# A graph-network kernel on one core: the first running sum of each build step placed ahead of the one-hots

## The diff under test

The running sum 0 of a step is issued ahead of the step's first two source one-hots, and ahead of the wait for the one-hot buffers; each of the sums 1 to 4 moves up by two one-hots with it. Sums 5 and 6 and all else stay where they were.

```diff
--- before.py
+++ after.py
@@ -1080,18 +1080,18 @@
                         last = V.tensor_scalar(o[:, b % 2, k * P:(k + 1) * P], iotab[:], column[:, bass.ds(n * AT + k, 1)], None, ALU.is_equal)
                         if o is b_oD and k == AT - 1:
                             last.then_inc(S("bl_oh"), 1)
+                running(0)
                 if n is not None:
                     wait_count(dve, S("bl_mm"), (n - 1) * 2 if not isinstance(n, int) or n > 1 else 0)
-                for k in range(3):
-                    hot(b_oS, slm, 2 * k)
-                    hot(b_oS, slm, 2 * k + 1)
+                for k in range(1, 4):
+                    hot(b_oS, slm, 2 * k - 2)
+                    hot(b_oS, slm, 2 * k - 1)
                     running(k)
                 hot(b_oS, slm, 6)
                 hot(b_oD, dlm, 0)
-                running(3)
+                running(4)
                 hot(b_oD, dlm, 1)
                 hot(b_oD, dlm, 2)
-                running(4)
                 if x is not None:
                     dve.wait_ge(S(f"l0_row{b % 2}"), (2 * i + b // 2 + 1) * 16)
                     wait_count(dve, S("l0_g"), x - 1)
```

## What the kernel has to compute

```python
# layer 0
out = x @ root + bias
for r in range(12):
    mask = edge_type == r
    num = segment_sum(where(mask[:, None], x[src], 0.0), dst, num_segments=N)
    cnt = segment_sum(mask.astype(x.dtype), dst, num_segments=N)
    out = out + (num / maximum(cnt, 1.0)[:, None]) @ W[r]
x = layernorm(x + relu(out))
# layers 1 to 3 use sums over edges, both ways
agg = x + segment_sum(x[src], dst, num_segments=N)      # A x
agg_t = x + segment_sum(x[dst], src, num_segments=N)    # A^T x
```

## The kernel as it stood

| | before |
|---|---|
| time, median of 3 runs | 5874.83 us (5873.17 to 5876.19) |
| the profiled execution: time, span | 5876.19 us, 5874.5 us |
| VectorE (DVE) busy | 3784.6 us, 64% |
| TensorE (PE) busy | 3703.6 us, 63% |
| GpSimd (POOL) busy | 2807.4 us, 48% |
| ScalarE (ACT) busy | 978.5 us, 17% |
| running sums | 1,407, the first at 1302.7 us, the last at 2493.5 us |

### Profiler output for the unedited kernel

One profiled execution on the slowest core, in us unless ns is written; L12 is line 12 of the kernel. 1 busy time (PEld: TensorE's weight loads), 2 busy tenths in 40 slices (PEclk: granted clock), 3 DMA queues, 4 the chain that ended last, 5 costly groups with the idle time before them and its releaser, 6 DMA issues. The chain is left out here.

```text
span 5874.5 us, 124784 instructions
## 1 busy us (share of the span) xinstructions
PE 3703.6 (63%) x25719; PEld 2410.9 (41%) x25720; DVE 3784.6 (64%) x15337; ACT 978.5 (17%) x2602; POOL 2807.4 (48%) x3351
## 2 busy tenths in 40 slices
PE   3655555555555555569177777576777778567766
PEld 1434343334444444433155555424555544222222
DVE  8866666679999999945355555425666654432332
ACT  1000000011111111100022222203444420000000
POOL 0677777746666666627877777402333310000000
PEclk9999999999999999979577677787898975588888
DMA  1111111154444444547288888864666655266856
GB/s 39 33 29 33 29 33 29 36 128 123 122 122 122 122 122 123 115 86 267 59 256 261 261 262 263 179 273 123 193 194 191 194 155 121 69 279 279 323 244 249
DMA packets 900117, 902.10 MB, mean 154 GB/s; under 512 B 333618, under 2 KB 802546, under 8 KB 899697
## 3 DMA queue, kind: packets, MB, share of 16 engines
q1 hardware_dynamic: 589292, 684.66, 37.0%
q0 software_dynamic: 92464, 100.07, 8.1%
q10 hardware_dynamic: 218240, 115.91, 6.7%
HBM read 642.18 MB, written 257.97 MB: 153 GB/s over the span
## 5 line engine op out<-in xcount | busy, mean ns | idle before, releaser
L589 POOL DMA_INDIRECT F<-p_d,srci x832 | 828.4, 996 | 221.7 <-issue 190.8
L543 POOL DMA_INDIRECT slots<-small x782 | 808.1, 1033 | 231.6 <-issue 231.6
L580 POOL DMA_INDIRECT F<-y_d,NR x832 | 796.5, 957 | 222.3 <-issue 191.4
L1812 PE MATMUL ps<-WK,xb 128*128 128x512 bf16 (+3 forms) x2100 | 520.2, 375 | 117.7 <-DVE rest L1206 45.0
L1756 PE MATMUL ps<-WK 128*128 128x64 f32 x1664 | 408.5, 427 | 136.9 <-issue 123.8
L1680 PE MATMUL ps<-WK 25*128 25x25 f32 x1564 | 342.3, 384 | 237.0 <-DVE WK L893 237.0
L1075 DVE SCALAR_TENSOR_TENSOR WK<-WK,ps 128x128 f32<-128x128 f32 x1407 | 477.3, 339 | 5.4 <-DMA A_sd<-WK 4.6
L1966 PE MATMUL ps<-F,WK 128*128 128x64 bf16 x4224 | 406.0, 221 | 85.7 <-DVE WK L1057 37.5
L1680 PEld LDWEIGHTS ps<-WK 25*128 25x128 f32 x1564 | 336.9, 327 | 262.1 <-DVE WK L893 134.4
L1737 PE MATMUL ps<-WK 128*128 128x128 bf16 x1407 | 186.1, 310 | 400.3 <-DVE WK L1080 400.3
L597 POOL TENSOR_TENSOR WK<-WK 128x256 bf16<-128x256 f32 x208 | 148.9, 716 | 601.1 <-ACT WK L1558 601.0
(11 more groups left out here) (385 smaller groups left out, 7593.3 us busy)
## 6 DMA issues: line engine op xcount, KB each, us to landing
WK<-A_sd SPq DMA_DIRECT2D x125, 832.0 KB, 7.8
WK<-A_sd SPq DMA_DIRECT2D x125, 768.0 KB, 7.7
WK<-dlrow_d SPq DMA_DIRECT2D x624, 128.0 KB
A_sd<-WK SPq DMA_DIRECT2D x804, 64.0 KB
WK<-A_ds SPq DMA_DIRECT2D x50, 832.0 KB, 7.8
h_d<-WK ACTq DMA_DIRECT2D x208, 192.0 KB
WK<-h_d SPq DMA_DIRECT2D x208, 192.0 KB, 3.6
g_d<-WK POOLq DMA_DIRECT2D x208, 192.0 KB
```

The lines of the kernel that those rows point to most:

```text
L543: nc.gpsimd.indirect_dma_start(out=slots, out_offset=bass.IndirectOffsetOnAxis(ap=idx[0:lanes, b, k:k + 1], axis=0), in_=rec[0:lanes, b, k ...
L580: nc.gpsimd.indirect_dma_start(out=l_y[:, n % 4, k, :], out_offset=None, in_=table, in_offset=bass.IndirectOffsetOnAxis(ap=yidx[:, n * H + ...
L589: nc.gpsimd.indirect_dma_start(out=pgr[:, n % 3, k, :], out_offset=None, in_=p_d, in_offset=bass.IndirectOffsetOnAxis(ap=srci[:, n * H + k ...
L1812: last = nc.tensor.matmul(ps[0:rows, c, 0:c_w], lhs, rows_in[:, j % 5, c_at - at:c_at - at + c_w], start=begin, stop=end)
```

## Measured

Slower: a run takes 0.83% more time than it did.

| | before | after |
|---|---|---|
| time, median of 4 runs each | 5874.19 us (5873.17 to 5876.19) | 5923.53 us (5920.96 to 5926.10) |
| ratio | | 1.0083 (95% interval 1.0070 to 1.0096) |
| the profiled execution: time, span | 5876.19 us, 5874.5 us | 5934.07 us, 5932.4 us |
| first to last running sum of the build stage | 1190.8 us | 1238.1 us |
| one step, mean of some 80 steps between 1500 and 1980 us | 5.914 us | 6.149 us |

The change made the kernel slower by 0.8%, 49 us. In the two profiled executions the build stage is longer by 47.3 us, which is 201 steps times 0.235 us. The profiled execution of the kernel after is 10.5 us above its median, and 57.9 us longer than that of the kernel before; of the rest, 11.8 us lie behind the stage (3381.0 to 3392.8 us), where the two kernels do the same.

A forecast was written before the change was run, and what follows sets the result against it. VectorE was taken to bound the build stage: 0.12 us more a step, less up to 0.06 given back, leaves 0.06 to 0.12 us times 201, 12 to 24 us. Forecast 5894 us, slower by 0.3%, range 5872 to 5928.

The forecast's parts named there:

- That VectorE limits the build stage, so that every added interval counts in full: Build stage, 201 steps: VectorE idle only 5.4 us before 1,407 running sums, so no slack and added time is on the path.
- That the sum must now wait for the copy just ahead: Step start: sum 0 reads b_same; with the two one-hots between them gone, it must wait for the copy itself.
- That this wait costs 0.03 us behind the copy's end, 0.12 us a step: Copy to sum 0: start 0.16 + 0.03 = 0.19 us after the copy's start instead of 0.07, 0.12 us more every step.
- That 0.06 us come back, as the first pair of one-hots falls from 0.38 to 0.32 us: First one-hot pair with its sum: 0.64 us against 0.58 for the next; perhaps those 0.06 us of waits pass behind the copy.
- That a reordering changes only the intervals at which an instruction waits: VectorE in the build stage: instructions overlap by start, so only start-to-start intervals with a wait can change; no work is removed.
- The rival that the product of TensorE comes too late: Sum 0 needs the fourth product, over near 2201.05 ahead of 2201.30; if later, a few tens of us more; no chance given.
- That the sums' earlier block writes release nothing that matters: Block writes and what follows move 0.3 us earlier in a step; no engine at the limit waits for them.

## Review

### Why the direction of the prediction was right and its size was too small

The main cause of the measured outcome, 49 us slower, is a row of semaphore waits on VectorE that the change left uncovered. The first running sum of a step reads b_same, and its four waits (copy of b_same, product, previous sum, write of its buffer) are taken one by one by the sequencer, with the copy's first. So the other three begin only when the copy is done: the sum starts 0.300 us behind the copy's end. With two one-hots in between all but 0.055 us of this was hidden; with the sum right behind the copy, it is idle time in nearly every one of the 201 steps. With the copy's semaphore tested last, and nothing else changed, the sum starts 0.055 us behind the copy's end, the step falls from 6.149 to 5.944 us, and the ratio to the kernel before from 1.0083 to 1.0009. So of the 0.403 us that came in between the copy and the sum, 0.25 are the order of the waits; the 0.15 us left are the copy itself and the one wait for it.

- **That VectorE limits the build stage, so that every added interval counts in full: right.** The stage grew by 47.3 us between the profiled executions, 201 x 0.235 us is 47 us, and the kernel's median grew by 49 us.
- **That the sum must now wait for the copy just ahead: right.** With the copy moved ahead of layer 0's one-hots, the changed kernel's ratio is 1.0003.
- **That this wait costs 0.03 us behind the copy's end, 0.12 us a step: the step that failed.** It measured 0.300 us behind the end, and 0.403 us a step. The 0.03 us were read from a reduction that waits for the product just ahead of it, at the end of the stage. This was a price for another row of waits: that reduction carries its one wait itself, and the trace has no sequencer instruction between the two. Where the sum needed no product, and so had one wait less, it started 0.197 us behind the copy's end. The code showed the four waits and their order; the prediction counted only the one that was new on the path.
- **That 0.06 us come back, as the first pair of one-hots falls from 0.38 to 0.32 us: right in size, 0.054 us.** It was the end of the same row of waits, longer than the two one-hots over it: with the copy's semaphore tested last in the kernel before, the pair takes 0.324 us too.
- **That a reordering changes only the intervals at which an instruction waits: wrong, and it hid a second return.** Other one-hots got shorter by 0.114 us a step in the changed kernel (0.168 in all, with the 0.054). The forecast net of 0.06 to 0.12 us stands against 0.403 - 0.168 = 0.235 us, so 5894 us were forecast and 5923.5 us measured. That lies inside the range of 5872 to 5928 us, at its upper end, by luck: the only term forecast beyond 24 us was the product that comes too late, which did not happen, and of the true term of 0.403 us (81 us over 201 steps) the unforeseen return took 0.114 us (23 us).
- **The rival that the product of TensorE comes too late: wrong, although the profile of the changed kernel puts 59.9 us of waits down to it.** The fourth product is signalled 0.225 us before the copy ends. Made 0.3 us earlier by moving two one-hots, it left the sum 0.300 us behind the copy's end (ratio 1.0085), and the same 59.9 us went over to the copy's name.
- **That the sums' earlier block writes release nothing that matters: nothing speaks against it.** The running sums waited 5.0 us for their writes, against 4.6 before.

On the waits the Trainium skill bears, in Perfetto Trace Analysis, section Identifying Dependency Chains: an instruction that waits on several engines may have semaphore instructions put ahead of it that hold the further conditions. This case's trace agrees: three sequencer instructions with a wait each, at 0.038, 0.141 and 0.234 us behind the copy's end, stand ahead of the sum; one of them is a semaphore instruction, the other two hold a register operation as well.

TensorE's clock is no cause. In the build stage of the changed kernel it was granted at half, the level of 1.2 GHz, and before at full, 2.4 GHz (columns: stretch, its length, VectorE busy, clock, share of the DMA engines, GB/s):

```profile
1302.70:2493.50 1190.80, 1185.41 (x6009) 1.00 0.48 121
```

```profile
1302.70:2493.50 1190.80, 1132.34 (x5814) 0.50 0.47 117
```

The first line is the kernel before, the second the changed one. There the clock fell at 1273 us, 29 us ahead of the first sum; in the 123 us before, TensorE was busy for 78.5 us, in the kernel before, where it stayed at full, for 79.9 us. But the seven products of a step took 0.93 us in both, with their first and last starts 0.61 us apart. Of the variants of the changed kernel, the one with the last one-hots moved ran this stage at full clock in its profiled execution and had the ratio 1.0085; the one with the copy's semaphore tested last ran it at half and had 1.0009. And six executions of the changed kernel with a mean clock of 0.87 took 5920 to 5926 us, six with 0.75 to 0.76 took 5915 to 5934 us.

What stays open is why one-hots are longer in one order than in another. It does not go with the speed of the order: with the last one-hots moved, the slower step of 6.206 us has layer 0's four at 0.825 us. Between 1500 and 1980 us, 107 of 324 one-hots of layer 0 took over 0.33 us in the kernel before, all of them begun 0.46 to 0.74 us after the start of a gather instruction on GpSimd; in the changed kernel, whose step places that gather a little differently, it was 1 of 312. In the traces of the six further runs, too, every such long one-hot began 0.45 to 0.74 us after a gather, and in all eight kernels each of the 371 begun 0.61 to 0.67 us after one was long. Not all within the wider span are: in the changed kernel 154 began near 0.50 and 0.70 us, and none of them was long. This is a coincidence in time in the traces, and no run tested it.

### What to carry to other kernels

Before an instruction is moved next to the one that it depends on, count its waits and look at their order: those behind the late one are paid after it, here at about 0.09 us each, and only work already under way on the engine hides them. The same goes for a loop's branch between the two. Test the semaphore that comes last as the last one. A wait's releaser in a profile is inferred; where the named engine was done well before, read the sequencer's instructions and the time of the signal, or move the signal and see whether the wait moves.

### What the runs showed of the hardware

- VectorE's sequencer took about 0.04 us from the end of an instruction to the first wait on it, 0.09 to 0.10 us for each further wait instruction (0.141 and 0.234 us behind the copy's end), and 0.066 us more to the start of the sum. The two steps of 0.09 to 0.10 us follow wait instructions that also hold a register operation, the 0.066 us one that does not; behind one that does, it was 0.084 us (0.238 to 0.322). How much is the wait and how much the register operation is not told apart.
- The order of the same four waits was worth 0.24 us a step where nothing was under way (0.305 against 0.066 us behind the copy's end, mean of all steps; 0.300 against 0.055 in the commonest form).
- A loop's branch on VectorE's sequencer was followed by its next instruction 0.29 us later on the mean (49 branches, with the copy placed ahead of layer 0's one-hots), and the sum behind it started 0.31 us later than in the other steps (1.18 against 0.87 us behind the copy's end).
- Halving TensorE's granted clock did not lengthen the batch of seven 128x128 bf16 products: 0.93 us at 2.4 GHz and at 1.2 GHz, the two signals of a batch 0.32 us apart at either.
